# Attention in double steps: scores of two steps, then the weighted sums of the two before

**Trace summary.** One profiled execution on the slowest core, in us unless ns is written; L12 is line 12 of the kernel. 1 busy time (PEld: TensorE's weight loads), 2 busy tenths in 40 slices (PEclk: granted clock), 3 DMA queues, 4 the chain that ended last, 5 costly groups with the idle time before them and its releaser, 6 DMA issues.

```text
span 2190.5 us, 25109 instructions
## 1 busy us (share of the span) xinstructions
PE 1840.2 (84%) x7189; PEld 924.5 (42%) x7189; DVE 1421.1 (65%) x2516; ACT 745.2 (34%) x872; POOL 343.7 (16%) x371
## 2 busy tenths in 40 slices
PE   0548999999988999999889999998999999437774
PEld 0224444444554444445444444454444444313332
DVE  2776677786667767866677777666755563327775
ACT  0013333333443333334433333444343334113332
POOL 3400000000005100000041000000410000147766
PEclk9867999999999999999999999999999999669988
DMA  7010000000000000000000000000000000012220
GB/s 230 7 39 0 1 1 0 24 15 1 1 20 30 12 0 20 19 1 1 20 19 10 0 0 1 1 1 20 14 8 0 0 0 1 30 55 64 72 74 24
DMA packets 33164, 45.80 MB, mean 21 GB/s; under 512 B 19836, under 2 KB 21329, under 8 KB 31528
## 3 DMA queue, kind: packets, MB, share of 16 engines
q1 hardware_dynamic: 20520, 25.12, 4.3%
q0 software_dynamic: 10240, 8.80, 1.4%
q10 hardware_dynamic: 2304, 10.65, 1.2%
HBM read 20.91 MB, written 30.74 MB: 24 GB/s over the span
## 4 chain that ended last, share of the span: by engine, by line
PE 60%; DVE 24%; issue 9%; SPq 2%; ACT 2%; POOL 2%; DVEq 1%; DMA 0%; ACTq 0%; POOLq 0%
PE ps_o L653 17%; PE ps_a L569 12%; PE ps_s L750 8%; PE ps_s L749 8%; DVE mx L1176 6%; PE ps_a L575 3%; DVE h L1166 3%; PE ps_o L835 2%; PE ps_m L665 1%; PE ps_m L608 1%; PE ps_s L826 1%; PE ps_m L661 1%; POOL slots_x L490 1%; PE ps_a L815 1%; SPq L385 1%
## 5 line engine op out<-in xcount | busy, mean ns | idle before, releaser
L941 ACT ACTIVATE p<-ps_s 128x1024 f32<-128x1024 f32 x512 | 523.6, 1023 | 999.1 <-PE ps_s L750 998.9
L1176 DVE TENSOR_REDUCE mx<-ps_a 128x1 f32<-128x512 f32 x1024 | 685.1, 688 | 239.0 <-PE ps_a L569 229.7
L653 PE MATMUL ps_o<-p,xs 128*64 128x512 f32 x2048 | 553.7, 619 | 0.0
L569 PE MATMUL ps_a<-kh,q 128*128 128x512 f32 x1024 | 438.9, 451 | 69.1 <-DVE mx L1176 50.2
L750 PE MATMUL ps_s<-q,kl 128*128 128x512 f32 x1024 | 405.9, 402 | 3.3
L749 PE MATMUL ps_s<-q,kh 128*128 128x512 f32 x960 | 403.6, 420 | 0.0
L569 PEld LDWEIGHTS ps_a<-kh,q 128*128 128x128 f32 x1024 | 185.1, 191 | 382.8 <-DVE mx L1176 295.3
L749 PEld LDWEIGHTS ps_s<-q,kh 128*128 128x128 f32 x960 | 182.1, 190 | 180.5 <-issue 97.0
L504 POOL COPY xw_now<-xw 128x780 f32 x16 | 13.6, 852 | 1394.1 <-DVE put_at L1280 1343.7
L750 PEld LDWEIGHTS ps_s<-q,kl 128*128 128x128 f32 x1024 | 192.7, 190 | 50.0 <-DVE q L1186 15.9
L653 PEld LDWEIGHTS ps_o<-p,xs 128*64 128x64 f32 x2048 | 101.8, 135 | 175.5 <-issue 165.7
(11 more groups left out here) (180 smaller groups left out, 1469.9 us busy)
## 6 DMA issues: line engine op xcount, KB each, us to landing
slots_x<-xcen ACTq DMA_DIRECT2D x16, 650.0 KB, 8.5
xhl<-slots_x SPq DMA_DIRECT2D x40, 260.0 KB, 2.7
xh<-in_x SPq DMA_DIRECT2D x8, 528.0 KB, 5.8
xc<-in_x SPq DMA_DIRECT2D x8, 512.0 KB, 7.7
out<-h SPq DMA_DIRECT2D x4, 1024.0 KB, 3.9
out<-p,add_at POOLq DMA_INDIRECT x160
slots_x<-xw_now,put_now POOLq DMA_INDIRECT x96, 2.2
xs<-in_L_ffn_w SPq DMA_DIRECT2D x24, 64.0 KB
```

Source lines behind the costliest of these rows:

```text
L569: pe.matmul(ps_a[:, p % 2, :], q1[:, par, qt * P:(qt + 1) * P], kh[:, kc * 512:(kc + 1) * 512], start=True, stop=True).then_inc(a_full, 1)
L653: mm = pe.matmul(ps_o[D * i:D * (i + 1), :], xs[:, 2 * j + i, :], p32[:, j % R32, i * 512:(i + 1) * 512], start=(j == 0), stop=(j == STEPS ...
L941: act.activation(p32[:, j % R32, :], ps_s[:, 2 * (j % 2):2 * (j % 2) + 2, :], ACT.Exp, scale=SCALE).then_inc(p_ready, 1)
L1176: dve.tensor_reduce(mx[:, a % QT, a // QT:a // QT + 1], ps_a[:, p % 2, :], AX.X, ALU.max).then_inc(a_used, 1)
```

**Timings so far.**

| | before |
|---|---|
| time, median of 3 (lowest to highest) | 2193.34 us (2193.04 to 2194.54) |
| profiled execution, its own time / span | 2192.2 / 2190.5 us |
| TensorE matmuls busy | 1840.2 us, 84% |
| VectorE busy | 1421.1 us, 65% |
| ScalarE busy | 745.2 us, 34% |
| chain that ended last | PE 60%, DVE 24%, issue 9% |
| maximum reductions (L1176, DVE) | 1024 of 688 ns |
| exponentials (L941, ACT) | 512 of 1023 ns |
| mean granted TensorE clock | 0.942 of full |

**Computes.**

```
wdyn = conv2_w @ relu(bn(conv1_w @ x + conv1_b)) + conv2_b      # 9 taps a pixel
h = sum over taps of (shifted x) * wdyn                          # (4, 4096, 64)
q, k, v = layernorm(h) @ Wq.T + bq, ... Wk, ... Wv
prob = softmax(q @ k.T / 8, masked by rows)                      # 4096 x 4096 an image
h = h + (prob @ v) @ Wo.T + bo
logits = layernorm(h) @ gate_w + gate_b                          # top-1 expert, capacity 1.25
h = h + relu(buf @ w1 + b1) @ w2 + b2, scattered back            # for kept tokens
```

**Change tried.** The steps are taken in pairs. The scores of steps 2m and 2m+1 are made, with one ring entry between the two score tiles of a step and the others behind them; then `weigh_pair(m - 1)` runs the weighted sums of steps 2m-2 and 2m-1, one behind the other. The last pair of a group runs at its own end, behind the product that turns the row maxima (`max_rows`), so that no sum is carried into the next group, and `take_o` moves to the end of the group on ScalarE. The ring lists of four kinds are laid out anew; the number of entries, the products and the buffers stay as they are.

```diff
--- before.py
+++ after.py
@@ -88,16 +88,15 @@
     FR = 10
     ROW = 2 * D + 2
     NOBODY = float(2 ** 20)
-    LAG = 3
-
-
-
-    PLAIN = ["", "", "", "aaa", "aaa", "aa", "a", "aaa", "aaa", "aaa", "aaa", "aaa", "aaa", "aaa", "aa", "", ""]
+
+
+
+    PLAIN = ["", "", "aa", "aaa", "aa", "aaa", "aa", "aaa", "aa", "aaa", "aa", "aaa", "aa", "aaa", "aa", "", ""]
     RING = {
         "plain": PLAIN, "last": [""] * 17,
-        "norm": ["", "", "", "", "aaa", "aa", "aaa", "aaaa", "aaaa", "aaaa", "", "aaaa", "aaaa", "", "aaaa", "", ""],
-        "root": ["", "", "", "aaaa", "aaaa", "a", "a", "aaaa", "aaaa", "", "aa", "", "aaaa", "aaaa", "aaaa", "", ""],
-        "taps": ["", "", "tt", "tt", "ttaa", "aaaa", "", "taa", "aaaa", "taa", "aaaa", "taaa", "aaaa", "aaa", "aaaa", "", ""],
+        "norm": ["", "", "", "a", "aa", "aaa", "aaa", "aaaa", "aaa", "aaa", "", "aaa", "aaa", "a", "aaa", "aaa", ""],
+        "root": ["", "", "aa", "aaa", "aaa", "aaa", "a", "aaa", "aaa", "", "a", "", "aaa", "aaaa", "aaa", "aaa", ""],
+        "taps": ["", "t", "tt", "t", "taa", "aaa", "taa", "aaa", "taa", "aaa", "taa", "aaa", "taa", "aaa", "aaaa", "aaa", ""],
         "keys": ["", "", "k", "a", "aak", "a", "a", "aaa", "k", "aaak", "aaak", "aaaa", "aak", "aaa", "ka", "aaak", "aaaaa"],
         "logits": ["", "", "", "", "aaal", "aaal", "aaal", "aaal", "aaaal", "aaaal", "aaaal", "aaaal", "aaaa", "", "", "", "c"],
     }
@@ -728,65 +727,56 @@
 
                 first = isinstance(g, int) and g == 0
                 last_bank = None
+
+                def weigh_pair(m):
+                    for j in (2 * m, 2 * m + 1):
+                        if j == 0 and not (first and kind == "plain"):
+
+                            pe.wait_ge(oT_ready, im * G + g)
+                        weigh(t0, j, im if first else None)
+
                 for j in range(STEPS):
 
-                    if j >= LAG:
-                        lagged = (t0, j - LAG)
-                    else:
-                        lagged = None if first else (t0 - STEPS, STEPS - LAG + j)
-                    pe.wait_ge(p_ready, t0 + j - 1) if j >= 2 or not (first and kind == "plain") else None
+                    if j >= 2 or not (first and kind == "plain"):
+                        pe.wait_ge(p_ready, t0 + j - 1)
                     here = list(entries(kind, j))
                     if j == 0:
 
                         for n in range(2):
                             pe.matmul(ps_s[:, n, :], kh[:, n * P:(n + 1) * P], q1[:, par, :], start=True, stop=False)
                         pe.wait_ge(mrow_ready, im * G + g + 1)
-                    for i in range(4):
-                        if i < 2:
-                            n = 2 * j + i
-                            dst = ps_s[:, 2 * (j % 2) + i, :]
-                            if j > 0:
-                                pe.matmul(dst, kh[:, n * P:(n + 1) * P], q1[:, par, :], start=True, stop=False)
-                            mm = pe.matmul(dst, kl[:, n * P:(n + 1) * P], q2[:, par, :], start=False, stop=True)
-                            if i == 1:
-                                mm.then_inc(s_full, 1)
-                            if i == 1 and j == 0 and -1 in BANK[kind]:
-                                bank(im, g, par, kind, -1, None)
-                                last_bank = BANK[kind][-1]
-                        elif i == 2 and lagged is not None:
-                            if j == LAG and not first:
-
-                                pe.wait_ge(oT_ready, im * G + g)
-                            weigh(*lagged, im if first else None)
-                        if i == 1 and j in BANK[kind] and not (BANK[kind][j] == "post" and kind == "plain" and first):
-                            bank(im, g, par, kind, j, last_bank)
-                            last_bank = BANK[kind][j]
-                        if i < len(here):
-                            p, what, n = here[i]
-                            ring(im, g, par, kind, base, p, what, n)
-                    for p, what, n in here[4:]:
+                    for i in range(2):
+                        n = 2 * j + i
+                        dst = ps_s[:, 2 * (j % 2) + i, :]
+                        if j > 0:
+                            pe.matmul(dst, kh[:, n * P:(n + 1) * P], q1[:, par, :], start=True, stop=False)
+                        mm = pe.matmul(dst, kl[:, n * P:(n + 1) * P], q2[:, par, :], start=False, stop=True)
+                        if i == 0:
+                            for p, what, n in here[0:1]:
+                                ring(im, g, par, kind, base, p, what, n)
+                    mm.then_inc(s_full, 1)
+                    for at in ((-1, 0) if j == 0 else (j,)):
+                        if at in BANK[kind] and not (BANK[kind][at] == "post" and kind == "plain" and first):
+                            bank(im, g, par, kind, at, last_bank)
+                            last_bank = BANK[kind][at]
+                    for p, what, n in here[1:]:
                         ring(im, g, par, kind, base, p, what, n)
                     if kind == "logits" and j == CHOOSE:
                         max_rows(im * G + g + 1)
-                if kind == "keys":
-
-                    here = list(entries(kind, STEPS))
-                    for i in range(2 * LAG):
-                        if i % 2 == 0:
-                            weigh(t0, STEPS - LAG + i // 2)
-                        if i < len(here):
-                            p, what, n = here[i]
-                            ring(im, g, par, kind, base, p, what, n)
+                    if j % 2 == 1 and j > 1:
+
+                        weigh_pair(j // 2 - 1)
+                if kind != "logits":
+                    for p, what, n in entries(kind, STEPS):
+                        ring(im, g, par, kind, base, p, what, n)
                 if kind not in ("last", "logits"):
                     max_rows(im * G + g + 1)
+                weigh_pair(STEPS // 2 - 1)
                 if kind == "logits":
                     for p, what, n in entries(kind, STEPS):
                         ring(im, g, par, kind, base, p, what, n)
 
             def finish(base):
-                t0 = (B * G - 1) * STEPS
-                for i in range(LAG):
-                    weigh(t0, STEPS - LAG + i)
 
                 pe.wait_ge(h_ready, B * G - 1)
                 project(B * G - 1, 1)
@@ -947,8 +937,6 @@
                     for p, what, n in entries(kind, j):
                         if what == "k":
                             take_k(im + 1, base, p, n)
-                    if j == LAG - 1 and not first:
-                        take_o(im * G + g - 1)
                     if kind == "root" and j == 8:
                         root(2 * im + 1, 0 if more else N, N + 24)
                     if kind == "logits" and j == 4:
@@ -957,12 +945,11 @@
                     for p, what, n in entries(kind, STEPS):
                         if what == "k":
                             take_k(im + 1, base, p, n)
-                    take_o(im * G + g)
                 if kind == "logits":
                     exp_logits(im - 1)
+                take_o(im * G + g)
 
             def finish(base):
-                take_o(B * G - 1)
                 root(2 * B, N + 24, 2 * N)
                 for c in range(KC):
                     take_x2(B - 1, c, base, list(range(KC)))
```

**Forecast.** The prediction took TensorE to bound the attention loops and summed 2193 + 40 (plain groups) + 36 (tap groups) - 15 (groups without maxima) = 2254 us. It said 2250 us, range 2180 to 2315, slower with chance 0.78.

**Outcome.** Change in run time: +8.9%.

The changed kernel takes 2389.1 us (2388.18 to 2389.55, 4 runs) beside 2193.94 us for the kernel before: ratio 1.0891, 95% interval 1.0869 to 1.0912, 195 us slower. One of the four runs of the kernel before took 2470.0 us and not the 2193.0 to 2194.5 us of the others; the ratio leaves it out. All products and reductions are as many as before.

What follows compares the result with a forecast made beforehand.

Steps and rivals of the forecast that it cites:

- Each pair of sums saves 0.36 us, 92 us in all: TensorE's weighted sums: each of 256 pairs saves about 0.36 us, 92 us of work, all on the path.
- The double step gives the saving back: Maxima in a double step: VectorE idles during the sums, the fifth maximum waits about 0.4 us, some 1.6 us a group.
- The wait for the next query, 1.7 us, and for the residual, 1.9 us longer: Plain group: about 1.7 us new wait for the next query tile; after the projection, VectorE's residual about 1.9 us longer.
- A plain group +2 us, for about 20 groups +40: Plain groups: each gains 2.9 + 0.4 us and loses 5.2, so +2 us; +40 for about 20.
- A tap group +3 us: The 12 tap groups, six entries a double step and an extra VectorE sum per tap: +3 us each, +36.
- Groups without maxima give back some 15 us: Groups with no maximum products: they win back 2.9 us each, some 15 us in all.
- It might end faster if the residual's delay were absorbed by sums that run later: Rival: later sums absorb query and residual delays, 92 us minus some 50 remain, 2150 us; chance of faster 0.18.

**Why the prediction had the direction right and the size wrong.**

The forecast was 2250 us, slower; measured were 2389.1 us, 195 us more than before and not 57. The main cause is this: the change takes the weighted sums out of the places in which TensorE, with work at hand, used to wait for VectorE, above all behind the projection of the group before. With the projection put behind the entries of its step, right ahead of a pair of sums, the kernel took 2275.9 us, 113 us of the 195 gone.

**Each pair of sums saves 0.36 us, 92 us in all.** The price per pair was right: a pair of sums takes 1.87 us to the next product, 0.86 us more than a lone one with its 1.01, and in plain groups taking the pairs apart, in the kernel with the moved projection, cost 2.9 us beside 46.25. That all 92 us lie on the path was wrong. With the projection moved, taking seven of eight pairs apart cost 26 us over the whole kernel, and in the twelve tap groups, in which VectorE also multiplies and sums taps, nothing (58.5 us alone, 58.9 in pairs).

**The double step gives the saving back.** Forecast: the fifth maximum waits 0.4 us, since VectorE drains two banks and idles under the pair. Right: the double step is 5.43 us, two single steps were 5.43. With reductions over half the columns it fell to 5.16. The saving is there and is eaten by a wait that the old order, with the sum between the entries, did not have: with that order given up and the sums still alone, two steps took 5.80.

**The wait for the next query, 1.7 us, and for the residual, 1.9 us longer.** Right in a plain group: 1.85 us, and 3.26 beside 1.58.

**A plain group +2 us, for about 20 groups +40.** Measured +5.2 in the plain groups of the last image, and 84 us over the 19 groups with maxima that are not tap groups. The waits were there in their sizes; left out was what follows them. After the wait of 3.26 us the granted clock stood at 0.50, and the next pair of sums took 3.6 us in place of 1.87. With the waits filled by repeated products the same results came as late, the clock stayed at 1.00 and the plain group became 2.8 us shorter, the whole kernel 64 us. That is the missing term, and 64 us is its measured size for the waits that were filled. The norm groups, taken for plain ones, became 8.0 us longer each: they have, beside the wait behind the projection, one of 4.2 us (1.7 before) while VectorE normalises the next image.

**A tap group +3 us.** This is the step that failed most: measured +10.1, times twelve 121 us. It was given without a row of a tap group. There, in the kernel before, the step with the projection had no ring entries, so that no wait followed it; the new list puts a tap product and two maxima into that step, and the second maximum behind the projection waits 3.3 to 3.5 us, all of it new. The tap input, which cost 0.54 us behind a weighted sum, costs 2.12 without it, and the clock falls to half behind both. All waits of TensorE in a tap group come to 8.7 us, and were 2.2. With the projection behind its entries a tap group was 5.0 us shorter, with the long waits filled 2.7.

**Groups without maxima give back some 15 us.** Only one group has none, the last; from its first score product to the end of the program the time fell by 9.4 us, in part because three sums are no longer carried into it.

**It might end faster if the residual's delay were absorbed by sums that run later.** It was not, in this kernel, because the ring entries of the same step stand ahead of these sums and wait first; with the projection put behind them the wait was gone.

The two halves of the change were also run alone. The new lists in the old step took 2267.0 us (+73), the pairing with the old lists 2348.5 us (+155): both parts uncover waits, and partly the same ones, behind the projection above all.

Not settled is the rest of 82 us by which the kernel with the moved projection stays behind the one before. Its tap groups are 5.1 us longer each, 61 us; the groups that make keys or route are 3 us longer each. In the tap groups the wait of 2.12 us for the tap input, and the half clock behind it in most of them, can be read from the trace, and so can many short waits for banks, but no run took them away one by one.

**What to carry to other kernels.**

Before gathering short independent pieces of work into a block, list every place at which one of them covers another engine's latency; the price of the gathering is those waits, and it is to be read for each kind of step and not for the plainest one. Put work that another engine must answer (here a projection) directly ahead of the block, with its consumer behind it. And charge a new wait of TensorE of two or three microseconds with the slower clock that can follow it: here useless products in the gaps, which made no awaited result come sooner, gave 64 us back.

**What the runs showed of the hardware.**

The clock was the surprise. In the kernel before, the wait of 1.58 us behind the projection of a plain group left the granted clock at 1.00 (all four plain groups of the last image), and in its root groups the clock fell to 0.50 behind waits of 3.1 to 3.3 us. In the changed kernel it fell to 0.50 behind the waits of 2.12 us for the tap input and behind those of 3.2 to 3.5 us behind the projection, with TensorE nearly always busy after them; in a plain group it stayed there for some 6 us from the end of the wait.

The length of the wait alone does not decide it. In the kernel with the moved projection the same wait of 2.12 us for the tap input left the clock at 1.00 in three of the twelve tap groups, and these took 57.2 us, while seven in which it fell once took 58.7 to 58.8, 1.5 us more.

The Trainium skill, page "TensorE: Matmul & The Clock Gate", section "HAM oscillation — how this bites in real kernels", puts the loss at half of the time under the lower clock, which is the (1 - clock) times length used above: by that, an estimate from the page, 112 us would have come back with the waits filled (about 120 less about 8). Measured were 64. In the trace of the changed kernel, from the first group to the last, TensorE stood idle in 39 of the 242 us at the lower clock, which accounts for some 20 us of the difference; for the rest, that other engines set the pace in part of that time is a guess that no run shows.
